# Set-up without a barrier, modulation rows on four partitions, and gated output weights four tiles later

**Profiler page.** One profiled execution on the slowest core, in us unless ns is written; L12 is line 12 of the kernel. 1 busy time (PEld: TensorE's weight loads), 2 busy tenths in 40 slices (PEclk: granted clock), 3 DMA queues, 4 the chain that ended last, 5 costly groups with the idle time before them and its releaser, 6 DMA issues.

```text
span 1911.5 us, 31887 instructions
## 1 busy us (share of the span) xinstructions
PE 1727.4 (90%) x11562; PEld 989.8 (52%) x11562; DVE 1408.2 (74%) x2643; ACT 1105.7 (58%) x2066; POOL 1139.8 (60%) x1062
## 2 busy tenths in 40 slices
PE   5599979999899888999979987999997999799997
PEld 4477544444377644444447754444435775444443
DVE  4598768777578796777748877777756887677774
ACT  0388434656568643566648854356665884346664
POOL 0487236766858424766768722576676861377665
PEclk7799999999999998999989999899998999999999
DMA  4000143001110026002020004500111001430101
GB/s 129 0 2 2 37 146 91 18 10 42 56 34 2 1 93 166 23 10 51 1 88 2 2 1 141 132 9 17 42 34 56 2 2 46 153 75 17 33 19 45
DMA packets 55717, 87.45 MB, mean 46 GB/s; under 512 B 13316, under 2 KB 32004, under 8 KB 52868
## 3 DMA queue, kind: packets, MB, share of 16 engines
q1 hardware_dynamic: 55560, 85.40, 15.6%
HBM read 47.20 MB, written 35.70 MB: 43 GB/s over the span
## 4 chain that ended last, share of the span: by engine, by line
PE 69%; DVE 13%; ACT 10%; POOL 4%; issue 3%; SPq 1%; POOLq 0%; DMA 0%; ACTq 0%; DVEq 0%
PE PS L1311 12%; PE PS L1457 11%; PE PS L1445 9%; PE PS L1209 6%; DVE MXP L979 6%; PE PS L1470 6%; PE PS L1389 3%; PE PS L1234 3%; PE PS L1217 3%; PE PS L1244 3%; ACT HT L591 2%; ACT HTR L594 2%; PE PS L1360 2%; PE PS L1379 2%; PE PS L1224 1%
## 5 line engine op out<-in xcount | busy, mean ns | idle before, releaser
L560 POOL TENSOR_TENSOR TS<-PR 128x1024 f32<-128x1024 f32 (+1 forms) x256 | 573.3, 2239 | 298.6 <-ACT PR L777 281.1
L979 DVE TENSOR_REDUCE MXP<-PS 128x1 f32<-128x512 f32 x960 | 598.0, 681 | 177.7 <-PE PS L1311 174.3
L777 ACT ACTIVATE PR<-PS 128x512 f32<-128x512 f32 x960 | 504.6, 602 | 360.9 <-PE PS L1445 357.6
L1311 PE MATMUL PS<-KOP,QOP 96*128 96x512 f32 x960 | 421.1, 451 | 43.5 <-DVE MXP L979 41.9
L1445 PE MATMUL PS<-QOP,KOP 97*128 97x512 f32 x960 | 377.9, 407 | 12.6 <-ACT PR L777 12.6
L1311 PEld LDWEIGHTS PS<-KOP,QOP 96*128 96x128 f32 x960 | 185.3, 194 | 305.3 <-DVE MXP L979 208.6
L1457 PE MATMUL PS<-PR,V 128*32 128x512 f32 x1920 | 273.4, 606 | 0.0
L1445 PEld LDWEIGHTS PS<-QOP,KOP 97*128 97x128 f32 x960 | 180.6, 191 | 78.1 <-ACT PR L777 50.2
L1470 PE MATMUL PS<-TS,ones 128*32 128x512 f32 x960 | 133.2, 593 | 5.4 <-POOL TS L560 5.4
L1209 PE MATMUL PS<-W1T,HTR 128*128 128x512 f32 x384 | 116.3, 442 | 21.8 <-POOL HTR L449 21.8
L1244 PE MATMUL PS<-PB,QKT 64*128 64x256 f32 x1536 | 124.9, 295 | 0.7 <-DVE QKT L910 0.4
(11 more groups left out here) (153 smaller groups left out, 2658.3 us busy)
## 6 DMA issues: line engine op xcount, KB each, us to landing
KOP<-k_scr SPq DMA_DIRECT2D x84, 256.0 KB, 6.8
k_scr<-QKS SPq DMA_DIRECT2D x64, 256.0 KB, 3.1
QOP<-q_scr SPq DMA_DIRECT2D x180, 64.0 KB, 2.0
q_scr<-QKS SPq DMA_DIRECT2D x40, 256.0 KB, 2.8
X<-in_L_attn_x_dram SPq DMA_DIRECT2D x16, 512.0 KB, 4.7
out_dram<-X SPq DMA_DIRECT2D x16, 512.0 KB, 3.1
QOP<-MXT SPq DMA_DIRECT2D x224, 0.5 KB
KOP<-QKS SPq DMA_DIRECT2D x36, 64.0 KB, 2.0
```

The lines of the kernel that those rows point to most:

```text
L560: g.tensor_tensor(sums(k)[:, 0:len(stage)], pair[:, :, 0], pair[:, :, 1], ALU.add).then_inc(S["psum_t"], 1)
L777: a.activation(PR[:, k % 2, w, q], bank(score_bank(p, n, w, q)), ACT.Exp).then_inc(S["ex"], 1)
L979: v.tensor_reduce(MXP[:, u % 2, i, kc:kc + 1], bank(max_bank(p)), AX.X, ALU.max).then_inc(S["am_rd"], 1)
L1311: mm(bank(max_bank(p)), QOP[0:96, u % QS6, i * P:(i + 1) * P], KOP[0:96, h % KS6, kc * CH:(kc + 1) * CH], start=True, stop=True).then_inc( ...
```

**Starting point.**

| | before |
|---|---|
| median of 3 runs | 1911.62 us (1908.49 to 1914.94) |
| profiled execution | 1913.27 us, span 1911.5 us |
| mean granted TensorE clock | 0.96 |
| PE (TensorE matmul) busy | 1727.4 us, 90% |
| DVE (VectorE) busy | 1408.2 us, 74% |
| ACT (ScalarE) busy | 1105.7 us, 58% |
| POOL (GpSimd) busy | 1139.8 us, 60% |

**Computes.**

```python
mod = (_silu(L0_c) @ L0_wmod).reshape(L0_c.shape[0], 6, 1, -1)      # L0_c 4x256, L0_wmod 256x1536
sa, ca, ga, sb, cb, gb = (mod[:, 0], mod[:, 1], mod[:, 2], mod[:, 3], mod[:, 4], mod[:, 5])
ga = (2 * (ga >= 0) - 1) * jnp.maximum(jnp.abs(ga), 0.25)
gb = (2 * (gb >= 0) - 1) * jnp.maximum(jnp.abs(gb), 0.25)
h = _layernorm(x, axis=-1) * (1 + ca) + sa
x = x + ga * attn(h, Wq, Wk, Wv, Wo, bo, proj)   # 16 heads, 64 random features each
h = _layernorm(x, axis=-1) * (1 + cb) + sb
x = x + gb * ffn(h, norm_w, norm_b, q_w, q_b, k_w, k_b, v_w, v_b, o_w, o_b)   # 8 heads, softmax over 2048 keys

# attn, after Q, K, V = heads(Wq) / 4, heads(Wk), heads(Wv):
def favorplus_features(x, proj):
    xw = jnp.einsum('bhtd,hmd->bhtm', x, proj)
    xw = xw - jnp.max(xw, axis=-1, keepdims=True)
    return jnp.exp(xw) * jnp.exp(-0.5 * jnp.sum(x * x, axis=-1, keepdims=True)) + EPS
KV, Ksum = einsum('bhtm,bhtd->bhmd', phiK, V), sum(phiK, axis=2)
num, den = phiQ @ KV, phiQ @ Ksum + EPS
out = merged(num / den) @ Wo.T + bo
```

**Modification.** The transfers of the set-up are issued in another order (the condition, Wq, Wk, the first four tiles of x, then the rest), proj in 8 transfers of ScalarE's queue in place of 16 of SyncE's. The waits on `setup_ok` before the first tile become waits for the pieces that each step reads; the set-up's pieces stand between the steps of tile 0, with PSUM banks given by SETUP_BANK. The four modulation rows are computed on four partitions (one per batch), finished there, stored to DRAM (`mod_scr`) and read back as a broadcast to 128 partitions. WoG and BOG are formed in tile 4 of each batch rather than in its prelude, and BOG is added to tile t - 4 in tile t, to the last four tiles after the loop.

```diff
--- before.py
+++ after.py
@@ -93,11 +93,14 @@
     RECIPROCALS = ((3, 54), (2, 56), (1, 58), (0, 60))
     OUT_SLOTS = {3: 58, 2: 60, 1: 62}
     PER_P = 17
+    LAG = 4
+    SETUP_BANK = (0, 1, 7, 2, 6, 7, 0, 1)
     PIECES = (1, 2, 3, 4, 5, 6, 7, 10, 12, 14, 16, 18)
 
 
     k_scr = nc.dram_tensor("k_scr", (2, D, T), F32, kind="Internal").ap()
     q_scr = nc.dram_tensor("q_scr", (2, D, T), F32, kind="Internal").ap()
+    mod_scr = nc.dram_tensor("mod_scr", (B, 4 * D), F32, kind="Internal").ap()
     one_scr = nc.dram_tensor("one_scr", (KS6, T), F32, kind="Internal").ap()
 
     with ExitStack() as ctx:
@@ -142,8 +145,8 @@
         CT = sb("CT", [P, KD, B], stack=s0)
         CE = sb("CE", [P, KD, B], stack=s0)
         SC = sb("SC", [P, KD, B], stack=s0)
-        SCB = sb("SCB", [P, KD, B, P], stack=s0)
-        GS = sb("GS", [P, 2, 2, D], stack=s0)
+        GS = sb("GS", [B, 2, 2, D], stack=s0)
+        MR = sb("MR", [B, 4, D], stack=s0)
         OB, VBC = sb("OB", [P, D], stack=s0), sb("VBC", [P, KD, P], stack=s0)
         s0.close()
 
...
@@ -315,33 +318,42 @@
 
         @block.sync
         def _(sp):
-            for w, src in enumerate((Wq, Wk, Wv, Wo, q_w, k_w, v_w, o_w)):
-                sp.dma_start(WN[:, w], src.rearrange("(e p) d -> p e d", p=P)).then_inc(S["w_in"], 16)
-            sp.dma_start(WM[:], wmod.rearrange("(k p) n -> p k n", p=P)).then_inc(S["c_in"], 16)
+            def load_w(w, src, signal):
+                sp.dma_start(WN[:, w], src.rearrange("(e p) d -> p e d", p=P)).then_inc(S[signal], 16)
+
+            def load_x(b, s):
+                sp.dma_start(X[:, slot(s)], xv[:, bass.ds(b * NC + expert[s], 1)].rearrange("p o t d -> p (o t) d")
+                             ).then_inc(S["x_first" if s == 0 else "x_rest"], 16)
+
+            wm = wmod.rearrange("(k p) n -> p k n", p=P)
             for k in range(KD):
                 sp.dma_start(CT[:, k], cond[:, k * P:(k + 1) * P].rearrange("b p -> p b"),
-                             allow_slow_non_contiguous=True).then_inc(S["c_in"], 16)
-            for dst, src in ((BO, bo), (OB, o_b)):
-                sp.dma_start(dst[:], src.rearrange("(a n) -> a n", a=1).broadcast_to([P, D])).then_inc(S["vec_in"], 16)
+                             allow_slow_non_contiguous=True).then_inc(S["ct_in"], 16)
+            load_w(0, Wq, "wqk_in")
+            load_w(1, Wk, "wqk_in")
+            load_x(0, 0)
+            sp.dma_start(WM[:, :, 0:2 * D], wm[:, :, 0:2 * D]).then_inc(S["wma_in"], 16)
+            load_w(2, Wv, "wv_in")
+            sp.dma_start(WM[:, :, 2 * D:], wm[:, :, 2 * D:]).then_inc(S["wmb_in"], 16)
+            for w, src in ((3, Wo), (4, q_w), (5, k_w), (6, v_w), (7, o_w)):
+                load_w(w, src, "wr_in")
             for n, src in enumerate((norm_w, norm_b, q_b, k_b, v_b)):
                 sp.dma_start(COLS[:, n], src.rearrange("(k p) -> p k", p=P),
                              allow_slow_non_contiguous=True).then_inc(S["vec_in"], 16)
-            sp.wait_ge(S["nb0"], 1)
-            for h in range(NH):
-                r, c = h % 2 * NM, (h // 8 * 4 + h % 4) * DK
-                sp.dma_start(PN[r:r + NM, h // 2, c:c + DK], proj[h]).then_inc(S["pj_in"], 16)
+            for dst, src in ((OB, o_b), (BO, bo)):
+                sp.dma_start(dst[:], src.rearrange("(a n) -> a n", a=1).broadcast_to([P, D])).then_inc(S["vec_in"], 16)
+            for s in range(1, NC):
+                load_x(0, s)
+            sp.wait_ge(S["mr_ok"], 1)
+            sp.dma_start(mod_scr, MR[:].rearrange("b m d -> b (m d)")).then_inc(S["mod_st"], 16)
+            sp.wait_ge(S["mod_st"], 16)
+            sp.dma_start(MODB[:].rearrange("p b m d -> p (b m d)"),
+                         mod_scr.rearrange("(a b) n -> a (b n)", a=1).broadcast_to([P, B * 4 * D])).then_inc(S["mod_in"], 16)
             sp.wait_ge(S["one_set"], 1)
             for i in range(KS6):
                 sp.dma_start(one_scr[i:i + 1, :].rearrange("o (p n) -> (o p) n", n=DH), ones[0:T // DH, :]
                              ).then_inc(S["one_st"], 16)
             sp.wait_ge(S["one_st"], 16 * KS6)
-
-            def load_x(b, s):
-                sp.dma_start(X[:, slot(s)], xv[:, bass.ds(b * NC + expert[s], 1)].rearrange("p o t d -> p (o t) d")
-                             ).then_inc(S["x_first" if s == 0 else "x_rest"], 16)
-
-            for s in range(NC):
-                load_x(0, s)
 
             def load_q(b, u):
                 h, c = units[u]
@@ -436,7 +448,7 @@
             g.memset(ones[:], 1.0).then_inc(S["one_set"], 1)
             g.memset(COLM[:], 0.0).then_inc(S["mk0"], 1)
             pool.wait_ge(S["mh_ok"], 1)
-            pool.wait_ge(S["setup_ok"], 1)
+
             def rsqrt_tile(b, t, par):
                 wait_all(pool, (S["ve1"], b * NT + t + 1))
                 g.tensor_tensor(RSTD1[:, par:par + 1], VE1[:, par:par + 1], minus_half[:, 0:1], ALU.pow
@@ -477,13 +489,20 @@
                 rsqrt_tile(b, 2, 0)
                 first_norm(b, 2, 0, 2)
 
+                low_h(b, 0)
+                norms(b, 0, 0)
+                low_h(b, 1)
+
+            def gated_output(b):
+                if b == 0:
+                    wait_all(pool, (S["mod_in"], 16), (S["setup_ok"], 1))
                 gate = MODB[:, bass.ds(b, 1), 0, :]
                 g.tensor_tensor(WoG[:], WoT[:], gate.broadcast_to([P, KD, D]), ALU.mult).then_inc(S["gated"], 1)
                 g.tensor_tensor(BOG[:], BO[:], gate.rearrange("p o d -> p (o d)"), ALU.mult).then_inc(S["gated"], 1)
 
-                low_h(b, 0)
-                norms(b, 0, 0)
-                low_h(b, 1)
+            def with_bias(b, t):
+                wait_all(pool, (S["gated"], 2 * (b + 1)))
+                g.tensor_tensor(X[:, t], X[:, t], BOG[:], ALU.add).then_inc(S["xb"], 1)
 
             def batch(b):
                 def tile(t, par, at):
@@ -497,14 +516,18 @@
                         norms(b, t + 1, 1 - par)
                     if at < NT - 2:
                         low_h(b, t + 2)
-                    src = X[:, t]
-                    wait_all(pool, (S["gated"], 2 * (b + 1)))
-                    g.tensor_tensor(src, src, BOG[:], ALU.add).then_inc(S["xb"], 1)
+                    if at == LAG:
+                        gated_output(b)
+                    if at >= LAG:
+                        with_bias(b, t - LAG)
                     if at < NT - 3:
                         rsqrt_tile(b, t + 3, 1 - par)
                         first_norm(b, t + 3, 1 - par, at + 3)
 
                 over_tiles(tile)
+                for t in range(NT - LAG, NT):
+                    with_bias(b, t)
+
                 def halves(s, h):
                     return slice(s * TPC + 2 * h, s * TPC + 2 * h + 2)
 
@@ -577,9 +600,15 @@
         @block.scalar
         def _(act):
             a = nc.scalar
-            act.wait_ge(S["c_in"], 16 * (1 + KD))
+            act.wait_ge(S["nb0"], 1)
+            for h0 in (0, 1, 2, 3, 8, 9, 10, 11):
+                r, c = h0 % 2 * NM, (h0 // 8 * 4 + h0 % 4) * DK
+                act.dma_start(PN[r:r + NM, h0 // 2:h0 // 2 + 3:2, c:c + DK],
+                              proj[h0:h0 + 5:4].rearrange("b m d -> m b d")).then_inc(S["pj_in"], 16)
+            act.wait_ge(S["ct_in"], 16 * KD)
             a.activation(CE[:], CT[:], ACT.Exp, scale=-1.0).then_inc(S["sig"], 1)
-            act.wait_ge(S["setup_ok"], 1)
+            act.wait_ge(S["modc"], 1)
+
             def modulated(b, t, at):
 
                 n = b * NT + t
@@ -625,6 +654,9 @@
                 a.activation(V1[:, par], bank(5)[:, 0:D], ACT.Copy).then_inc(S["v_sb"], 1)
 
             def query_features(b, t, half, at_bank=6):
+                if b + t + half == 0:
+                    act.wait_ge(S["setup_ok"], 1)
+                    act.wait_ge(S["mod_st"], 16)
                 wait_all(act, (S["eqt"], 2 * (b * NT + t) + half + 1))
                 a.activation(PHIQ[:, half * 4:half * 4 + 4, bass.ds(t * P, P)],
                              bank(at_bank).rearrange("p (g n) -> p g n", g=4), ACT.Copy, bias=FAVOR_EPS * PHI,
@@ -802,66 +834,74 @@
             dve.wait_ge(S["sig"], 1)
             own(v.tensor_scalar_add(CE[:], CE[:], 1.0))
             own(v.reciprocal(SC[:], CE[:]))
-            own(v.tensor_tensor(SC[:], SC[:], CT[:], ALU.mult))
-            for k in range(KD):
-                for b in range(B):
-                    v.tensor_copy(SCB[:, k, b], SC[:, k, b:b + 1].broadcast_to([P, P])).then_inc(S["sc_ok"], 1)
-            dests = [(W1T, 0, QS), (W1T, 1, QS), (WvT, 0, 1.0), (WoT, 0, 1.0),
-                     (W2T, 0, SCALE), (W2T, 1, 1.0), (W2T, 2, 1.0), (OWT, 0, 1.0)]
-            for w, (dst, o, s) in enumerate(dests):
+            v.tensor_tensor(SC[:], SC[:], CT[:], ALU.mult).then_inc(S["sc_ok"], 1)
+            def scores_weight(w):
                 dve.wait_ge(S["wT"], w + 1)
-                if w < 2:
-                    src = bank(w).rearrange("p (k n) -> p k n", k=KD)
...
```

(196 more changed lines are left out.)

**Effect.** The kernel now needs 1.7% less time.

| | before | after |
|---|---|---|
| median | 1910.05 us (1906.01 to 1914.94, 4 runs) | 1880.01 us (1879.50 to 1880.47, 4 runs) |
| ratio, 95% interval | | 0.9832 (0.9815 to 0.9848) |
| span of the profiled execution | 1911.5 us | 1877.3 us |
| mean granted TensorE clock | 0.960 | 0.968 |
| PE, DVE, ACT, POOL busy | 1727.4, 1408.2, 1105.7, 1139.8 us | 1717.3, 1399.4, 1105.2, 1141.8 us |

The account below looks back on a forecast made before the run. The prediction took TensorE as the bound in the tile loop, busy 19.49 of 20 us at full clock, with a serial set-up ahead of it. Sum: 1911.6 - 34 - 2 - 6 + 1 = 1871 us, range 1862 to 1884.

Parts of the forecast that it names:

- The set-up: Ahead of the tile loop: cheaper modulation rows and tile 0 run between the set-up's pieces take 34 us from the 74.18.
- The modulation rows: In the set-up: on four partitions, one round, a quarter of the matmuls (4 us) and an estimated 4 us of VectorE.
- The broadcast of the rows: The 2 MB broadcast after the set-up lands near 45 us, is first wanted in tile 4, so is hidden.
- Tile 1's inputs: At the start of the tile loop: tile 1's inputs are ready earlier, for about 2 us more.
- The gate's move: Gated weights leave the chain at each batch's start: 3 x 2.05 = 6 us in three later batches; 1 us off for collisions.
- The other half of that step: At the end of the stage: the four late additions are covered by the sums that follow.
- The rival named: TensorE at half clock well into the loop: some 80 us undo 40 gained, about 1912 or more; within 0.3% 0.02, slower 0.02.

**Why the prediction was right on the direction and the set-up, and wrong on the gate.**

The set-up is the cause of the gain. The change starts the first feature scores of the kernel at 39.25 us and not at 74.18 us, 34.9 us earlier, and the trace shows the kernel 33.3 us ahead at the last of its transposed shifts and 34.2 us at the end of its span; the timed runs give 32 us (29 to 35), and with the set-up changed and the gate put back for batches 1 to 3 the time was the same (1878.2 us, ratio 0.9826, against 0.9832).

**The set-up, said to give 34 us from the first scores.** Right in the sum, and near in its steps: first transposes said for 6 us, at 5.75; column modulation done at 19, at 20.3; tile 0 turned at 33, at 32.6 to 33.2; the signal at 40, at 39.04. The 34.9 us have four parts, told apart by kernels that had only some of them (first scores in each, us):

| kernel | first scores | step |
|---|---|---|
| before | 74.18 | |
| gate moved only | 72.41 | 1.8, WoG and BOG out of batch 0's prelude |
| and rows on four partitions | 61.17 | 11.2, TensorE's 16.1 us of products become 6.1 and VectorE's four rounds one |
| and the new order of transfers and pieces, barrier kept | 51.38 | 9.8 |
| and no barrier (the change) | 39.25 | 12.1, tile 0 between the set-up's pieces |

So no single part is the main one: barrier, rows and order of transfers give about a third each, in the order in which they are put on here. In timed runs the steps were about 10 us for the first two together (1901.56 against 1911.89), 7.5 for the third (1894.05) and 14 for the last (1880.01 in its own runs), each uncertain by some 4 us.

The prediction named two parts, the rows and tile 0, and of the order of transfers only the first weights, landed 4.2 us earlier. That third part was worth 9.8 us, and it is the landing of proj that moved most. Before, SyncE issued proj's 16 transfers one by one, from 14.3 to 23.8 us, and TensorE sat idle for the last of them:

```profile
25.78 1.97 PE L1162 MATMUL PS<-ident,PN 128*128 128x128 f32 x8 [9.66 <-DMA PN<-in_L_attn_proj_dram]
```

After, the same transposes start at 14.65 us. Tile 0, which had taken 17.2 us in a row, gave 12.1 of them.

**The modulation rows, said to cost 4 us each on TensorE and VectorE.** TensorE needed 5.4 us for 8 matmuls and not 4, VectorE 4.3 us. The first five matmuls start 0.81 to 0.86 us apart and the last ones 0.43, where 4 us, a quarter of the 16.13, supposes nearly all of them at 0.43. Before, 0.85 was the pace at a granted clock of 0.50 (34.4 to 38.0 us) and 0.43 the one at 1.00; after, the granted clock of this stretch reads 1.00, and the slow pace is there all the same. Rows and copy stand on the chain of waits to the signal, so this miss of 1.7 us is in the 39.04 us. With four partitions in place of 128 VectorE's copy of 1024 columns is no shorter; the two timelines:

```profile
40.34 1.23 DVE L850 COPY MODB<-PS 128x1024 f32<-128x1024 f32 x1 [8.91 <-PE PS L1188]
```

```profile
26.55 1.21 DVE L879 COPY MR<-PS 4x1024 f32<-4x1024 f32 x1 [4.04 <-PE PS L1228]
```

1.23 and 1.21 us: what went is three of the four rounds, not the width of one. The Trainium skill, VectorE: DVE Perf Modes, section "Why `tensor_reduce` can't reduce along partition axis", says that the data streams along the free dimension and each partition is a pipeline of its own; by that rule the number of partitions costs nothing, and these two rows agree.

**The broadcast of the rows, said to be hidden.** Right: issued at 32.6 us, it landed 8.5 us later, at about 41 us, and tile 4's use of it began at 79.2 us.

```profile
issues: line engine op xcount, KB each, median us to landing
...
MODB<-mod_scr SPq DMA_DIRECT2D x1, 2048.0 KB, 8.5
```

**Tile 1's inputs, said to give 2 us more.** It was 1.0: the second projection's copy is 35.9 us ahead, the first scores 34.9.

**The gate's move, said to give 6 us in the later batches less 1 us of collisions. This step failed.** It was read rightly that WoG and BOG stood on the chain of each prelude: without them the first projection of batch 1 came 1.9 us nearer to the batch's start, in batches 2 and 3 too. What failed is "In tile 4 GpSimd has room that the first four tiles' missing additions leave". GpSimd's work in a tile is about 6.2 us of the 7.3 that TensorE needs; with WoG (1.29 us) and BOG (0.74 us) tile 4 is 8.2 us of work, so GpSimd bounds that tile, and its step is 8.55 us in place of 7.3 (8.54 where the gate was moved alone; no such step where it was put back). Room left in tiles 0 to 3 isn't carried to tile 4, since GpSimd waits in each tile for ScalarE's exponents of that tile, XSK (1.63 us ahead of tile 4), and can't work ahead. Another 0.2 us is lost at the third step of the loop (7.56 against 7.38 us; 7.37 and 7.38 with the gate put back). So 1.5 of the 1.9 us are lost again in fixed places, and the rest is within what the traces scatter. The other half of that step, that the sums behind the loop cover the four late additions, is not contradicted: from the last tile to DENS (the copy of the key-value sums behind the loop) it is 11.2 to 12.1 us with them and without them. From the batch's first reciprocal root to DENS it is 136.74 us after and 136.68 before in batch 2: nothing. The three later batches together take 410.3 us there before and 412.2 with the gate put back in the changed kernel, 410.3 in the changed kernel, and 408.3, 412.0 and 411.1 in the three others with the gate moved (alone, with the barrier back, with the rows): there is no 6 us in them. In batch 0, whose prelude gain is part of the 34.9, the lead falls from 35.9 to 33.3 us, 1.3 of it at tile 4.

The difference from the forecast of 41 us is then told: the later gates 6 us too much, batch 0's loop 1.6 us (2.6 lost, 1 allowed), tile 1 another 1.0 us, against 0.9 us that the set-up gave more: 7.7 us, which leads from 41 to the 33.3 us at the last shift. That it fits to the tenth is luck: at DENS the lead of the four batches is 33.3, 32.9, 32.3 and 34.7 us, and the jump to 34.7 comes in code that the change doesn't touch. The timed 32 us (29 to 35) agree.

**The rival named, a half clock well into the loop,** did not come: the granted clock is 1.00 in the tile loop from 50 to 120 us, and about 0.75 between 30 and 50 us, where the kernel before had 0.50 between 60 and 70 us, 0.69 in the next ten and 1.00 from 80 us on.

Open: with the gate alone moved, the timed runs were 3.3 us faster (0.6 to 6.1), where batches 0, 2 and 3 of its trace show nothing gained up to DENS and batch 1's 2 us go with a higher granted clock; with the gate put back in the changed kernel they were no slower. So a gain of up to 2 or 3 us from the gate isn't excluded by the times.

**What to carry to other kernels.**

An operation taken off one chain is worth its time only if the place where it goes has that much room in that very step: add up the receiving engine's work for one step (here 6.2 us of 7.3, plus 2.0) before counting the gain. Room in earlier steps doesn't count when the engine waits for each step's data. Behind a set-up barrier, look for the idle time on each engine, and let the first tile run in it: here 2.1 us of delay to the set-up hid 14.2 us of tile 0. And look which load the engine waits for last: here it was not the eight large weights but the small proj, issued behind them in 16 pieces.

**What was not expected of the hardware.**

Eight transfers of proj on ScalarE's queue were issued from 1.7 to 7.1 us, and the last landed only at 14.6 us, 7.5 us after its issue, where before, with 16 on SyncE's queue behind the weights, the last one took 1.9 us. The weights and x on the other queue kept the DMA engines at 250 to 431 GB/s meanwhile. The Trainium skill, DMA: Bandwidth & Descriptors, section "Queues, rings and completion order", says that each DMA engine takes turns between the queues that have work, a packet at a time; by that rule a second queue shares the same engines rather than having its own, and these landings agree.

This landing stands on the chain of waits that ends at the first scores, behind it the transposes of proj and then, in TensorE's order, the column modulation (L1217) and the rows:

```profile
7.13 7.48 DMA PN<-in_L_attn_proj_dram
...
21.21 5.33 PE PS L1228 x8
```

TensorE was idle for 6.96 us ahead of L1209, and VectorE for 4.04 us ahead of the copy of the rows at 26.55 us. VectorE's splits of Wq and Wk, which the rows' product also waits for, ended at 16.47 us. I estimate from these that proj landed earlier could give up to 4 us more; no run tried it.
